# Seven more routed gate-and-up weight chunks converted to bf16 in DRAM ahead of their use

**Trace summary.** The page is one execution under the profiler, slowest core; times in us unless marked ns, Lnnn a source line. Parts: engine busy times, 40 slices in busy tenths (PEclk is TensorE's granted clock), DMA queues, the critical chain, the costliest instruction groups (busy, mean ns, idle before and its releaser), DMA issues.

```text
span 1533.2 us, 29994 instructions; the slowest of 8 cores (1517.1 to 1533.2 us)
## 1 busy us (share of the span) xinstructions
PE 1359.5 (89%) x9574; PEld 806.8 (53%) x9693; DVE 488.4 (32%) x1003; ACT 600.1 (39%) x848; POOL 280.4 (18%) x313
## 2 busy tenths in 40 slices
PE   1786797899999999999899899999999989998884
PEld 1343332356666665454344597777777764443331
DVE  5575168741111112655311231111111110140415
ACT  4444577159999995333100241111111112222120
POOL 2000158200000201311050100000000004344241
PEclk9889899999999999999899999999999999999997
DMA  9999965899999999565789999999999999999998
GB/s 228 233 164 153 110 101 100 106 112 110 110 112 168 189 140 141 173 185 147 150 191 209 183 164 189 172 195 191 183 194 192 199 318 322 325 298 312 299 321 266
DMA packets 72234, 293.45 MB, mean 191 GB/s; under 512 B 12184, under 2 KB 16280, under 8 KB 49312
## 3 DMA queue, kind: packets, MB, share of 16 engines
q0 software_dynamic: 36240, 159.32, 65.2%
q1 hardware_dynamic: 31392, 118.50, 24.6%
q10 hardware_dynamic: 4464, 13.71, 2.7%
HBM read 377.86 MB, written 97.55 MB: 310 GB/s over the span
## 4 chain that ended last, share of the span: by engine, by line
PE 63%; DMA 16%; issue 8%; DVE 6%; ACT 4%; POOL 1%; SPq 1%; another core or an unknown queue 0%; ACTq 0%; DVEq 0%; POOLq 0%
PE PS L1332 22%; PE PS L1167 8%; PE PS L1187 7%; PE PS L1282 6%; PE PS L1217 6%; PE PS L1129 4%; DMA ring<-wgu 4%; PE PS L1080 3%; DMA eo<-eo_st,eid 3%; DMA g<-eo 3%; DMA x_in<-x_full 3%; DMA out<-bt 2%; PE PS L1109 2%; ACT A_T L720 1%; DVE stats L804 1%
## 5 line engine op out<-in xcount | busy, mean ns | idle before, releaser
L1332 PE MATMUL PS<-ring,hTs 128*128 x2944 | 370.0, 272 | 12.3 <-DMA ring<-wgu 7.3
L1332 PEld LDWEIGHTS PS<-ring,hTs 128*128 128x128 bf16 x2944 | 282.6, 97 | 90.1 <-issue 27.9
L720 ACT ACTIVATE A_T<-PS,ebias 128x1024 bf16<-128x1024 f32 x256 | 262.0, 1113 | 51.1 <-PE PS L1167 50.3
L777 ACT ACTIVATE sg<-PS 128x128 f32<-128x128 f32 x184 | 51.1, 278 | 321.5 <-PE PS L1332 321.5
L1332 PE MATMUL PS<-ring,a_sp 128*128 x628 | 157.9, 390 | 19.1 <-DMA ring<-w_bf 12.2
L1187 PEld LDWEIGHTS PS<-V,A_T 128*128 128x128 bf16 x2048 | 134.6, 97 | 62.2 <-issue 9.4
L1187 PE MATMUL PS<-V,A_T 128*128 128x129 bf16 x2048 | 159.5, 220 | 1.7 <-issue 1.3
L1037 DVE TENSOR_TENSOR at<-sg,PS 128x128 bf16<-128x128 f32 x184 | 53.0, 288 | 328.6 <-ACT sg L777 326.9
L1167 PE MATMUL PS<-q,K 128*128 128x512 bf16 x462 | 140.9, 377 | 12.6 <-issue 7.2
L519 POOL DMA_INDIRECT eo<-eo_st,eid x92 | 93.0, 1011 | 203.1 <-issue 102.8
L791 ACT ACTIVATE eo_st<-PS 128x512 f32<-128x512 f32 x92 | 54.9, 597 | 173.3 <-PE PS L1332 121.7
(11 more groups left out here) (193 smaller groups left out, 1289.9 us busy)
## 6 DMA issues: line engine op xcount, KB each, us to landing
ring<-wgu POOLq DMA_DIRECT2D x56, 1024.0 KB, 24.7
ring<-w_bf SPq DMA_DIRECT2D x44, 1024.0 KB, 16.1
w_bf<-wdn POOLq DMA_DIRECT2D x32, 1024.0 KB, 28.4
x_in<-x_full SPq DMA_DIRECT2D x16, 1024.0 KB, 10.5
g<-eo SPq DMA_DIRECT2D x56, 256.0 KB
w_bf<-wgu POOLq DMA_DIRECT2D x8, 1024.0 KB, 27.5
x_t<-x_full SPq DMA_DIRECT2D x8, 1024.0 KB, 10.5
WoT<-woT POOLq DMA_DIRECT2D x1, 8192.0 KB, 95.9
```

What stands on the lines that cost most here:

```text
L720: e.activation(self.A_T[:, third], self.PS[:, half], AF.Exp, bias=self.ebias[:, 0:1], scale=SCL).then_inc(self.exp_out, 1)
L777: e.activation(self.sg[g % 2][:, :], self.bank(g % 4, P), AF.Silu).then_inc(self.silu_out, 1)
L1332: ins = e.matmul(out, stat, self.ring_bytes[:, bass.ds(at + first, 2 * width)].bitcast(BF16), **flags)
```

**Old kernel.**

| what | us |
|---|---|
| median of 3 runs (1534.25 to 1538.68) | 1536.39 |
| the profiled execution | 1535.03 |
| its span, slowest core (core 0) | 1533.2 |
| spans of cores 0 to 7 | 1533.2, 1527.8, 1517.1, 1532.2, 1521.4, 1531.1, 1522.9, 1531.0 |
| busy, core 0: matmuls, ScalarE, VectorE, GpSimd | 1359.5, 600.1, 488.4, 280.4 |

**Computes.**

```python
# attention: q, k, v from latents of 512, 16 heads of 128
x = x + attn(layernorm(x))
# feed-forward: h = rmsnorm(layernorm(x))
probs = softmax(h @ router_w)                 # 8 experts
topv, topi = top_k(probs, 2); topv /= sum(topv)
eo  = einsum('tef,efd->ted', silu(h @ w_gate[e]) * (h @ w_up[e]), w_down)
moe = einsum('te,ted->td', w_dense, eo)
sh  = silu(h @ sw_gate) * (h @ sw_up) @ sw_down
out = x + moe + sh                            # w_gate, w_up: 8 x 2048 x 1024, f32
```

**Patch.** The list `W_BF` of positions that are copied to bf16 in DRAM ahead of time gains the gate-and-up positions 19, 27, 37, 43, 51, 53 and 59, beside those that it had (35 and every eighth from 15 to 63), so that it holds 51 in place of 44. These seven chunks are then loaded by SyncE's queue from `w_bf`, and no longer by GpSimd's queue from the f32 weights. The copies are made in the order of the list, so the seven that are new in time are the list's last, 44 to 50: one behind the shared chunk f = 0's load, one each at f = 1 and f = 2 after the bias additions and ahead of the waits, one behind f = 3's load, and three behind the load of the last shared chunk.

```diff
--- before.py
+++ after.py
@@ -72,7 +72,7 @@
 HG = (0,) * 4 + (1,) * 4 + (2,) * 4 + (3,) * 2 + (4,) * 6 + (5,) * 3
 
 W_BF = [p for p in range(NPOS)
-        if unit_at(p)[0] == "dn" or (p < 64 and (p % NE == 7 and p > 7 or p == 35) or unit_at(p)[0] == "sh")]
+        if unit_at(p)[0] == "dn" or (p < 64 and (p % NE == 7 and p > 7 or p in (19, 27, 35, 37, 43, 51, 53, 59)) or unit_at(p)[0] == "sh")]
 
 
 def cast_at(pos):
@@ -456,11 +456,13 @@
             if f == 1:
                 biased(4)
                 biased(5)
+                to_bf16(45)
                 e.wait_ge(self.tile_out[3], 32)
                 e.wait_ge(self.stt_done, 4)
             if f == 2:
                 biased(6)
                 biased(7)
+                to_bf16(46)
                 e.wait_ge(self.tile_out[5], 32)
                 e.wait_ge(self.stt_done, 6)
             if f == 3:
@@ -475,6 +477,12 @@
             if f == 7:
                 e.wait_ge(self.h_ready, 8)
             chunk(SG[f], d["sgu"][f])
+            if f == 0:
+                to_bf16(44)
+            if f == 3:
+                to_bf16(47)
+        for i in range(48, 51):
+            to_bf16(i)
 
         e.wait_ge(self.ht_out, 16)
         e.wait_ge(self.hd_sem, 16 * 8)
```

**After the run.** The kernel now needs 1.1% more time.

The changed kernel is slower: 1558.26 us median of 5 runs, beside 1538.68 us for the kernel before in 5 runs on the same chips. Two of the five runs of the changed kernel (1612.61 and 1651.42 us) were in a slow state, with the cores of one die at a lower clock, and ratios here use fast runs alone: 1553.25, 1554.46 and 1558.26 us against all five of the kernel before. The ratio is 1.0113 (95% interval 1.0087 to 1.0138).

A forecast was written before the change was run, and what follows sets the result against it. The prediction took the matmul engine to set the routed gate-and-up stage's pace although the DMA engines are full; 1536.4 us less 5 gained plus 2 for delayed first chunks gave about 1533 us, range 1526 to 1541 us.

The forecast's parts named there:

- The forecast's own sum: Whole kernel: about 1536.4 - 5 + 2 = 1533 us.
- a gain of 2 to 4 us: Routed gate-and-up stage: the slowest core gains only until core 7 and its like set the end, 2 to 4 us.
- a delay of up to 4 us: Start of the routed stage: copy time beyond the free room pushes back first routed chunks; their 2.2 us wait grows.
- 6.6 us of DMA time for each copy: Converting queue's 65.2% of 1533 us over 159 MB, per 1.05 MB chunk; seven copies cost 46 us, last three 20.
- 16 us that were free from 720 to 800 us: Last three copies, at 740 to 780: DMA shares 0.90 and 0.70 leave 4 + 12 = 16 us free.
- the four copies between the projection's tiles: Four of seven copies fall between the projection's tiles, where the DMA engines are not full.
- The strongest way to a slower kernel: Last copies delay h stores, gathers and first routed chunk by 8 us, clock falls: 1543 us; 0.15 for over 0.3% slower.
- The wait of 2.2 us: Start of the routed gate-and-up stage: one matmul-engine wait of 2.2 us, taken as for the first chunk.
- The seven plain loads save DMA time: Routed gate-and-up stage: seven chunks save 7 x 3.3 = 23 us of DMA time, nearly all awaited by no engine.
- The late wait of 5.1 us on core 0: Near the routed gate-and-up stage's end: core 0 waits 5.1 us for an f32 chunk, part of its 8.6 us to give.
- anything to give back: Late routed gate-and-up stage: core 7 shows no chunk wait; its largest wait is issue, 1.5 us in 8 pieces.

**Why the prediction was wrong.**

The cause of the slower kernel is the DMA time of the seven copies, about 67 us, put ahead of a stretch in which the DMA engines have next to nothing free. It comes out as a wait of the matmul engine for the first routed chunks: 11.3 to 25.5 us on the eight cores, where it was 0 to 2.4 us. The copies alone, with the loads of the kernel before, gave a wait of 14.1 to 29.0 us and a ratio of 1.0156; the seven changed loads alone, without the copies, gave 0.9964.

**What was forecast.** No change worth the name, 1533 us with a range of 1526 to 1541 us; measured were 1558.26 us against 1538.68 us on the same chips. Even by its ratio of 1.0113, on the 1536.39 us that the forecast started from, the kernel takes 1553.8 us, outside the range. The forecast's own sum was loose too, by little: it allowed a gain of 2 to 4 us and subtracted 5, and it named a delay of up to 4 us and added 2.

**The price of a copy was wrong.** The prediction took 6.6 us of DMA time for each copy, the mean of the whole converting queue. That queue carries copies and converting loads, beside other weights, gathers and scatters, and a window in which it holds one kind alone gives that kind's price. Core 7 of the kernel before, its DMA from 300 to 400 us, where only copies run, and then from 900 to 1200 us, where it loads f32 chunks into the ring (packets, MB, share):

```profile
q0 software_dynamic: 1485, 10.78, 99.1%
...
q0 software_dynamic: 5929, 43.18, 85.9%
q1 hardware_dynamic: 1008, 7.34, 8.5%
```

A copy of 1.049 MB costs 99.1 us / 10.78 x 1.049 = 9.6 us; a converting load into SBUF costs 0.859 x 300 / 43.18 x 1.049 = 6.3 us; a plain load costs 0.085 x 300 / 7.34 x 1.049 = 3.6 us. So the seven copies cost 67 us and not 46 us, the last three 29 us and not 20 us, and the loads save 7 x 2.6 = 18 us and not 23 us. A chunk that is moved costs 9.6 + 3.6 = 13.2 us of DMA time in place of 6.3 us. The three prices go roughly with what is read from and written to DRAM for a chunk: 2.10 + 1.05 MB for the copy, 2.10 MB for the converting load, 1.05 MB for the plain one, so 3.0 to 3.5 us for 1 MB. That is an estimate from these three rows; no run tried other sizes or types.

**The free DMA time was counted as if it could all be used, and each copy by itself.** The prediction set the last three copies against 16 us that were free from 720 to 800 us, and had 4 us left over. With the right price it is 29 against 16 us, 13 us left over; with only those three copies made, the matmul engine waited 7.5 to 20.0 us and the ratio was 1.0057. The prediction called the four copies between the projection's tiles free, since the DMA engines are not full there. Alone, they nearly are: 0.9985, with a wait of 0 to 4.3 us. With all seven they are not: the wait is 11.3 to 25.5 us and the ratio 1.0113, where the last three alone gave 7.5 to 20.0 us and 1.0057. Core 7 from 600 to 760 us after the change (length, busy by engine, clock, DMA share, GB/s):

```profile
600.00:640.00 40.00, 36.92 (x248) 19.00 (x247) 23.63 (x29) 10.92 (x12) 10.11 (x4) 1.00 0.89 195
640.00:680.00 40.00, 38.17 (x268) 20.00 (x265) 26.78 (x40) 13.15 (x15) 10.10 (x4) 1.00 0.74 194
680.00:720.00 40.00, 40.00 (x263) 20.54 (x262) 22.12 (x35) 13.23 (x15) 6.62 (x5) 1.00 0.83 186
720.00:760.00 40.00, 30.16 (x168) 14.42 (x167) 14.99 (x49) 7.13 (x9) 4.32 (x12) 0.83 1.00 171
```

The shares of 0.89, 0.74 and 0.83 still leave some 22 us of room up to 720 us, with the copies issued one at a time between the tiles; with all seven issued there they were 0.95, 0.82 and 1.00. From 720 us on the share is 1.00, and what is not done by then is a debt.

**The other places that were tried cost as much.** Core 7 from 900 to 1200 us, within the routed stage, before and after the change:

```profile
900.00:1200.00 300.00, 296.15 (x2523) 229.89 (x2520) 57.46 (x186) 47.40 (x150) 22.16 (x42) 1.00 0.99 185
...
900.00:1200.00 300.00, 296.27 (x2611) 233.60 (x2608) 61.08 (x190) 54.97 (x155) 17.96 (x34) 1.00 0.92 185
```

The stage is full before, at 0.99; after the change the share of 0.92 leaves some 24 us free, spread over the 300 us. With the last three copies moved behind the first twelve routed chunks, the wait at the start went, and one of 14.1 to 21.4 us came back later, most of it near 950 us on core 0: ratio 1.0139. Only this one later place was tried, with the three copies in one block; whether they could be spread over the later part of the stage, where this room is, stays open. With all seven between the tiles, the store of `h` took 47.0 us on core 7 in place of 21.7 us, and the matmul engine stood for 11.2 to 28.5 us in the shared chunks: ratio 1.0161. The store is issued on SyncE's queue and the copies on GpSimd's. That fits what the Trainium skill says in "DMA: Bandwidth & Descriptors", section "Issuing engines are not separate DMA queues": transfers of all engines end up on the same 16 DMA engines and interleave. The trace agrees: the store took those 47.0 us while copies from the other queue were outstanding.

**The strongest way to a slower kernel named the right transfer, by a wrong path and with too small a delay.** The prediction had the last copies delay the stores of `h`, with them the gathers and the first routed chunk by 8 us, then a fall of the clock: 1543 us. But the load of the first routed chunk was issued when it was before (822.1 us before, 822.2 us after, medians of the cores), and on core 7 the last store of `h` took only 4 us more. It was the landing that moved: 29.0 to 36.1 us after the issue before the change, 45.9 to 60.5 us after it, behind the copies in the same queue. (The wait of 2.2 us that the prediction put down to the first chunk was for the second; the first had landed just in time.) The first routed matmul came 21.7 us later (median of the cores), and the clock did fall with the wait: 0.71 from 840 to 880 us on core 7, 0.83 before, and 0.95 against 1.00 in the 80 us that follow. These rows are from core 7, before the change and after it:

```profile
840.00:880.00 40.00, 31.09 (x268) 23.97 (x265) 8.56 (x17) 10.94 (x16) 5.67 (x8) 0.83 0.89 167
880.00:960.00 80.00, 78.52 (x796) 65.47 (x794) 21.19 (x56) 24.53 (x48) 4.58 (x9) 1.00 0.93 168
...
840.00:880.00 40.00, 11.94 (x72) 6.49 (x69) 2.67 (x4) 3.13 (x4) 5.67 (x8) 0.71 0.96 191
880.00:960.00 80.00, 76.45 (x830) 67.04 (x830) 22.84 (x55) 29.54 (x50) 3.18 (x6) 0.95 0.93 178
```

The full clock is 2.4 GHz and the lower level 1.2 GHz; a mean of 0.71 is a stretch spent at both.

**What was right.** The seven plain loads save DMA time that hardly any engine waits for: with the loads alone the gain was 0.4%, with an interval that includes none. The late wait of 5.1 us on core 0 did vanish. The routed stage itself took 402.6 us before and 402.5 us after, as the median of the cores' times from first to last routed matmul: the stage gave back nothing in the median, and some us on the cores that were slow in it (core 0 409.1 to 403.1 us, core 7 407.5 to 402.7 us). So core 7 was not, as the prediction had it, without anything to give back.

**What stays open.** Of the 21.7 us by which the routed stage starts later, 2.2 us were made up by its last matmul in the medians, 3.7 us more in the down stage and 0.9 us behind it. Why the down stage was quicker was not tried. Nor was it tried why the shared chunks took 7 to 9 us longer on cores 0, 1 and 3. On core 1, the slowest of the profiled execution, the matmul engine's largest wait from 735 to 862 us after the change (total, times, longest) is one for which the profile shows nothing that was waited for. The same wait at the shared chunks' matmuls was shorter before:

```profile
PE PS L1290 <- issue: 7.2, 7, 2.1
...
PE PS L1282 <- issue: 3.1, 8, 0.7
```

**What to carry to other kernels.**

Price a DMA by a window in which only its kind runs, never by its queue's mean: source and destination change the cost, and a conversion ahead of time is paid twice, once as the copy and once as the load. Before work is moved to an earlier stage, follow the DMA share from there to the next transfer that the critical engine waits for: if it is full all the way, work beyond the room ahead of that stretch comes back as a wait, here for the first chunk, for a later one, or for a small store on another queue. Room counts only where the copies can be issued into it, and here a wait of the matmul engine cost some of its clock as well (0.95 in place of 1.00 in the 80 us behind it).

**What the runs showed of the hardware.**

A converting copy from DRAM to DRAM took 9.6 us of the 16 DMA engines for 1.049 MB written, against 6.3 us for the same conversion into SBUF: with the engines 99.1% busy on such copies alone, only 109 GB/s were written. And on core 7 a store of 0.5 MB on SyncE's queue took 47.0 us from issue to landing in the kernel that issued all seven copies between the projection's tiles, where converting copies on GpSimd's queue were outstanding; it took 21.7 us in the kernel before.
